# Adjacency build from sorted edge lists: rows of edges looked up five pairs of blocks ahead instead of three

**Profile.** How to read it: one execution, slowest core, us unless ns; L and a number is a source line. 1 busy time by engine, 2 the same in 40 slices (tenths; PEclk the granted TensorE clock), 3 DMA queues, 4 the chain that set the end, 5 groups by cost and what they waited for, 6 DMA issues and landing times. The chain is left out here.

```text
span 5157.8 us, 73227 instructions
## 1 busy us (share of the span) xinstructions
PE 4210.1 (82%) x26457; PEld 3160.7 (61%) x26457; DVE 3300.1 (64%) x4164; ACT 1970.1 (38%) x2683; POOL 2004.5 (39%) x1949
## 2 busy tenths in 40 slices
PE   3444444399999999999569999999999999999613
PEld 2444434388888888888436666666666666666512
DVE  4555556564555555543458888888888888888517
ACT  3343434355555555544123333333333333333202
POOL 2222221000000000000377777777777777777251
PEclk8666667699999999999579999999999999999855
DMA  5677677888888888853167777777777777777350
GB/s 82 58 61 59 60 58 60 135 258 243 256 247 252 251 244 258 246 159 113 52 167 207 204 203 207 202 203 205 203 203 203 207 203 203 205 204 202 102 94 25
DMA packets 1013702, 877.68 MB, mean 170 GB/s; under 512 B 705372, under 2 KB 811240, under 8 KB 1013218
## 3 DMA queue, kind: packets, MB, share of 16 engines
q1 hardware_dynamic: 951409, 742.04, 58.0%
q0 software_dynamic: 61936, 130.95, 11.1%
HBM read 594.87 MB, written 277.52 MB: 169 GB/s over the span
## 5 line engine op out<-in xcount | busy, mean ns | idle before, releaser
L2452 POOL DMA_INDIRECT e_x_rows<-x_table,src_s x1616 | 1643.8, 1017 | 553.5 <-issue 451.6
L1171 PE MATMUL acc<-t_wide,scaled 128*128 128x512 f32 (+1 forms) x6370 | 1418.0, 383 | 26.4 <-DVE t_wide L1263 26.4
L1171 PEld LDWEIGHTS acc<-t_wide,scaled 128*128 128x128 f32 x6370 | 1156.6, 188 | 270.5 <-issue 26.7
L1263 DVE CAST t_wide<-t_ring 128x1792 fp32r<-128x1792 uint8 x490 | 535.7, 1094 | 691.1 <-PE acc L1171 691.1
L1206 ACT CAST t_wide<-t_ring 128x1280 fp32r<-128x1280 uint8 (+1 forms) x490 | 647.1, 1321 | 644.6 <-PE acc L1171 644.6
L566 PE MATMUL lists_rows_ps<-lists_hot_lo,lists_hot_hi 128*128 128x196 fp8e4 x3200 | 436.6, 313 | 481.1 <-DVE lists_hot_hi L491 481.0
L566 PEld LDWEIGHTS lists_rows_ps<-lists_hot_lo,lists_hot_hi 128*128 128x128 fp8e4 x3200 | 378.1, 122 | 537.0 <-DVE lists_hot_hi L491 502.5
L1637 POOL MEMSET l_wdot<- 64x64 f32 x1 | 0.1, 146 | 1463.9 <-POOLq L1369 1463.9
L359 ACT CAST lists_staged<-lists_rows_ps 128x784 uint8<-128x784 f32 x400 | 314.0, 815 | 552.4 <-PE lists_rows_ps L566 550.6
L2631 ACT COPY e_out_rows<-e_turn_ps 128x1024 f32<-128x1024 f32 x202 | 204.5, 1013 | 682.1 <-PE e_turn_ps L2492 682.1
L2492 PE MATMUL e_turn_ps<-e_weighted,e_spot 128*128 128x128 f32 x3232 | 414.4, 281 | 10.9 <-DVE e_weighted L2723 10.8
(11 more groups left out here) (262 smaller groups left out, 5080.9 us busy)
## 6 DMA issues: line engine op xcount, KB each, us to landing
sums_table<-e_out_rows SPq DMA_DIRECT2D x202, 576.0 KB
t_ring<-adjacency_bytes SPq DMA_DIRECT2D x245, 400.0 KB, 3.6
t_ring<-adjacency_bytes SPq DMA_DIRECT2D x245, 384.0 KB, 4.0
q_first<-hop_zeros_q SPq DMA_DIRECT2D x101, 512.0 KB, 4.8
e_sh<-parts_sh SPq DMA_DIRECT2D x404, 128.0 KB
e_ea<-parts_ea SPq DMA_DIRECT2D x404, 128.0 KB
e_q_rows<-q_first SPq DMA_DIRECT2D x404, 128.0 KB
e_same<-same_row SPq DMA_DIRECT2D x404, 128.0 KB
```

The lines of the kernel that those rows point to most:

```text
L1171: mm = nc.tensor.matmul(acc[c][:, 0:n], U[p][:, b, :], wide[m % WIDE_RING][:, lo:lo + n], start=(b == 0 and p == 0), stop=(b == NB - 1 and ...
L1263: nc.vector.tensor_copy(wide[m % WIDE_RING][:, 0:SHARE], ring[m % RING][:, 0:SHARE]).then_inc(wide_dve, 1)
L2452: nc.gpsimd.indirect_dma_start(x_rows[i % XR][:, g * GT + t, :], None, x1_table, bass.IndirectOffsetOnAxis(ap=src_ix[:, at:at + 1], axis=0 ...
```

**Timings so far.**

| what | before |
|---|---|
| median of 3 runs | 5152.35 us (5151.62 to 5155.27) |
| the profiled execution: its time / its span | 5159.91 us / 5157.8 us |
| one-hots of the build on VectorE, first start to last end | 45.41 to 953.12 us |
| VectorE busy over the span | 3300.1 us (64%) |
| TensorE busy over the span | 4210.1 us (82%) |
| DMA engines busy, 88 to 935 us | 0.72 |

**Task.**

```python
src, dst = edges sorted by dst                     # 206250 edges, 6250 nodes
# layer 0: five hops over the normalised adjacency, then a dense layer
deg = segment_sum(1, dst); dinv = rsqrt(deg)
for _ in range(5):
    h = segment_sum(h[col] * (dinv[row] * dinv[col]), row)
    x_out += coef * h
x = layernorm(x + x_out @ weight.T + bias)
# layer 1: attention over the edges, softmax per dst, Wout
x = layernorm(x + layer1(x, edge_attr, edge_sh, src, dst))
```

**Modification.** Rows are counted and gathered for pair m+4 or m+5 instead of m+3, the counts inside them are made for pair m+3 instead of m+2, and VectorE takes both results one turn after ScalarE made them. The lists of pair m+2 are still gathered in turn m, by GpSimd behind the rows of pair m+4. The buffers keep their number and the operations their size and count.

```diff
@@ ScalarE
-                for m in range(-3, M):
+                for m in range(-5, M):
...
-                        if part == 0 and m + 3 < M:
-                            count_rows(m + 3)
-                        if part in (1, 2) and 0 <= m + 2 < M and part - 1 < len(of_pair[m + 2]):
+                        if part == 0 and m + 5 < M:
+                            count_rows(m + 5)
+                        if part in (1, 2) and 0 <= m + 3 < M and part - 1 < len(of_pair[m + 3]):
                             if part == 1:
-                                act.wait_ge(rows_got[(m + 2) % 2], gathered(m + 2))
-                            count_inside(m + 2, part - 1)
+                                act.wait_ge(rows_got[(m + 3) % 2], gathered(m + 3))
+                            count_inside(m + 3, part - 1)
@@ GpSimd
-                for m in range(M + 1):
+                for m in range(M + 2):
                     if m < M:
                         pool.wait_ge(row_ready, m + 1)
...
-                    if m >= 1:
-                        u = m - 1
+                    if m >= 2:
+                        u = m - 2
                         pool.wait_ge(start_ready, u + 1)
...
@@ VectorE
-                for m in range(-3, M):
+                for m in range(-4, M):
                     if 0 <= m + 1 < M:
                         list_runs(m + 1)
                     for j in range(NBATCH):
                         if m >= 0:
                             one_hots(m, j)
-                        if j == 0 and m + 3 < M:
-                            find_row(m + 3)
-                        if j == 2 and 0 <= m + 2 < M:
+                        if j == 0 and 0 <= m + 2 < M:
                             find_start(m + 2)
+                        if j == 0 and m + 4 < M:
+                            find_row(m + 4)
                     if 0 <= m + 1 < M:
                         decode(m + 1)
```

More of the change, by code:

```diff
@@ L495, in body @@
                 signed_rows, signed_inside, n = {}, {}, 0
-                for m in range(-3, M):
-                    if m + 3 < M:
+                for m in range(-5, M):
+                    if m + 5 < M:
+                        n += len(of_pair[m + 5])
+                        signed_rows[m + 5] = n
+                    if 0 <= m + 3 < M:
                         n += len(of_pair[m + 3])
[L499 to L502, removed]
+                        signed_inside[m + 3] = n
                 dve.wait_ge(pool_const, 1)
```

**Predicted.** The prediction took DMA engines busy with stores and gathers to bound a build turn near 27 to 28 us: about 235 us returned over some 23 turns, about 20 taken back, 5152 - 215 = 4937 us, between 4880 and 5000.

**After the run.** Faster: a run takes 5.6% less time than it did.

| what | before | after |
|---|---|---|
| median | 5154.85 us (5151.62 to 5160.95, 8 runs) | 4867.34 us (4862.59 to 4870.96, 8 runs) |
| ratio | | 0.944, 95% interval 0.943 to 0.945 |
| span of the profiled execution | 5157.8 us | 4864.7 us |
| first one-hot operation of the build starts | 45.4 us | 48.9 us |
| last batch of one-hots starts | 948.4 us | 650.5 us |

The kernel is 287.5 us faster, and the time comes from the build: the first matmul of the hops starts 292.0 us earlier (1019.9 against 727.9), and the spans differ by 293.1 us. The 100 batches of one-hots make 24.75 turns from the start of the first to the start of the last: 903.0 / 24.75 = 36.5 us a turn before, 601.6 / 24.75 = 24.3 us after.

What follows compares the result with a forecast made beforehand.

Steps and rivals of the forecast that it cites:

- both waits on the counts: In the build, VectorE's two waits on ScalarE's counts, made a turn earlier after the change, would go: 12 to 13 us a turn.
- the wait on the lists: VectorE's wait on gathered lists would shrink: gathers need some 14 us from release, with about 15 us of work between.
- the stores and not VectorE would end the turn: VectorE alone would turn in 22 us, but stores and gathers keep the DMA engines busy 27 us of a 37.7 us turn.
- the wait that the prediction named: In the build, stores fill three staging buffers and ScalarE waits for them, so a turn settles near 27 to 28 us.
- a turn settles near 27 to 28 us: Build turn after the change, down from 37.7 us, set by DMA engines 71.6% busy with stores and gathers, bytes unchanged.
- the 23 turns of the sum: Some 23 build turns that ran at 37.7 us would settle near 27 to 28 us, returning about 235 us.
- The prologue and the longer drain: Two turns of prologue at the start and a longer drain of stores at the build's end take back about 20 us.
- The 215 us forecast: Net gain of the whole kernel, all from the build: 5152 - 215 = 4937 us.
- The rival of the prediction: Gathers queue behind stores, lists land a turn's wait late, the turn stays 37.7 us: 5163 us; chance of slower 0.04.

**Why the prediction was right in its main mechanism and wrong in the floor of a turn.**

The prediction was 4937 us, between 4880 and 5000; measured were 4867.34 us. The main cause of the gain is that VectorE no longer waits in each turn for two counts that ScalarE has just made behind its evictions: 7.2 and 5.6 us a time before (71.5 us in 10 waits, 61.8 us in 11), no such wait after. The turn of the build fell from 37.7 to 24.7 us (the means of 23 turns, from the second opening of a turn to the last, are 37.8 and 24.7 us). No later stage changed its time: from the first matmul of the hops to the end it is 4137.9 us before and 4136.8 us after.

- That both waits on the counts would go (12 to 13 us a turn) was right: neither is left in the waits of the kernel after.
- That the wait on the lists would shrink to next to nothing was wrong: 3.2 us a turn stayed (51.9 us in 16 turns) of 3.6 (39.1 us in 11). The two gathers of rows ahead of the lists took the 5 us that the prediction had counted (326.06 to 330.91 us). But it had carried over 8.7 us from the first gather of lists to its use, and that became 13.0 us: beside the busier store queue a gather of lists landed in 10.5 us instead of 7.8. With the stores in long packets, and the gathers in the same order, they landed in 3.8 us and the wait was gone.
- That the stores and not VectorE would end the turn was right, but not by the wait that the prediction named. It had ScalarE wait for a free staging buffer; from 200 to 600 us ScalarE never did so, and VectorE was held up by the lists, which the stores had slowed. The floor under it is shown by three runs on another chip. With the lists gathered ahead of the rows the list wait went, ScalarE waited for stores instead (154.3 us in 400), and the time stayed at 0.9446 of the kernel before, against 0.944. With every store issued twice the turn in the middle of the build (openings between 200 and 580 us) went from 26.0 to 52.3 us. With the same bytes in packets of whole rows it fell to 21.7 us, and the kernel to 0.9242 of the time before.
- **The step that failed is the size of that floor: "71.6% busy, which is 27 us of a 37.7 us turn", and from it "a turn settles near 27 to 28 us".** It settled at 24.7 (the mean of the 23 turns; 25.2 in the middle of the build, between 200 and 580 us). The prediction added the share of the gathers (7.9%) to that of the stores (63.7%) and took 100% for full. After the change the two shares are 102.5% and 16.3%. With the row counts alone taken in the same turn again, the stores' share was 113.2%, though they moved less (22.64 MB in 400 us against 25.61). So a share is not bounded by 100%, and it is no measure of a rate. What the stores need when they are backed up could be read at the end of the build: evictions that waited only for stores, with no gather left, came at about 25 us a turn, and turns with all their gathers took 24.7. Nor do the gathers add to it: on the other chip, where a turn is about 1 us longer (an estimate from the kernel before, which took 24 us longer there), a turn in the middle of the build took 26.0 us with the stores once and 52.3 us with them twice, so one set of stores is 26.3 us, the whole of a turn, and the 3 us that the prediction had added for the gathers are not there. The stores' share alone, 63.7% of 37.7 us or 24.0 us, comes near the floor; as a share is no rate, that may be chance.
- The price of it: 2.8 us a turn (24.7 against 27.5) over the 23 turns of the sum is 64 us.
- The prologue and the longer drain were put at 20 us and took 9: the first one-hots start 3.5 us later, and the last step of the build comes 5.4 us later behind the last batch (666.4 - 650.5 against 958.9 - 948.4). The other 11 us of the miss are here. The 215 us forecast, with 64 and 11, make 290 us, against 287.5 measured.

The rival of the prediction, lists that land a whole turn's wait late, didn't come about: the landings grew by 2.7 us. The waits also turned out not to be additive. With the row counts alone taken in the same turn again, their wait came back with 6.5 us a turn. Against the kernel with the lists gathered first, on the same chip, the turn grew only from 26.0 to 28.3 us and the time by 57 us, since the waits for stores and lists then vanished: the lists landed in 5.7 us. That they did so because the store queue had slack, at 57 GB/s, is likely and not shown apart.

The Trainium skill, page "DMA: Bandwidth & Descriptors", section "Specifications", names 512 bytes as the smallest transfer for line rate. The runs agree: stores in pieces of 196 bytes came to no more than 64 GB/s, and the same stores in pieces of 6272 bytes landed in 2.9 us instead of 12.4.

**What to carry to other kernels.**

When a wait between engines is to be taken away, look for the floor under it, and read it from the queue that must drain each turn by itself, at the rate it shows when it is backed up; shares of several DMA queues don't add up to a limit of 100%. A change that takes off several waits is worth the distance to that floor and not their sum, and a wait that remains on a gather may be the floor showing through: what moves the floor (longer packets here, from 26.0 to 21.7 us a turn, in a run that put the entries in other places of the matrix) is worth more than taking off the wait (nothing here).

**What the runs showed of the hardware that wasn't expected.**

- The times of packets in the profile can add up to more than the engines have: the hardware queue's share was 102.5% after the change at 64 GB/s, 109.0% with the stores doubled at 61 GB/s, and 113.2% at 57 GB/s with the row counts taken in the same turn.
- Stores of 196-byte pieces to device memory ran at no more than 61 to 64 GB/s once their queue was full: 24.53 MB in 127091 packets, or 25.61 MB in 132647, over 400 us. The issue of one store on SyncE's queue took 2.9 us then (median), against 0.9 us in the kernel before with the same pieces and 0.4 us with whole rows; so the issue alone is not what takes the time. Which part behind it does is not shown.
- A queue full of such stores slowed gathers on another queue and was not measurably slowed by them: the lists landed in 3.8 us beside long packets and in 10.5 us beside short ones, while a turn took 26.0 us with the stores once and 52.3 us with them twice, which leaves nothing for the gathers.
